# Result sums, second-layer matmuls, three close groups, full-width indirect transfers and a second output bank: one bundle of moves in a fused GNN and expert kernel

**Profile.** One profiled execution on the slowest core, in us unless ns is written; L12 is line 12 of the kernel. 1 busy time (PEld: TensorE's weight loads), 2 busy tenths in 40 slices (PEclk: granted clock), 3 DMA queues, 4 the chain that ended last, 5 costly groups with the idle time before them and its releaser, 6 DMA issues.

```text
span 1958.7 us, 30719 instructions
## 1 busy us (share of the span) xinstructions
PE 1349.8 (69%) x6292; PEld 1012.9 (52%) x6292; DVE 1125.2 (57%) x3291; ACT 969.8 (50%) x2701; POOL 1089.4 (56%) x1086
## 2 busy tenths in 40 slices
PE   6813776765777677767677777677757766787765
PEld 4602444443655555555555555455545555566654
DVE  7332545555656565666565656666556656557553
ACT  3602444443655564555554555556545645556532
POOL 2165555665565565666656566656665656542352
PEclk9855556665878897878877878788878878789988
DMA  9354533334443544454544545454445444663463
GB/s 203 95 159 135 149 103 109 109 104 124 118 137 107 151 127 130 128 147 130 143 116 125 151 122 151 128 149 136 136 123 150 125 135 121 158 116 98 123 165 107
DMA packets 177052, 256.85 MB, mean 131 GB/s; under 512 B 47928, under 2 KB 137298, under 8 KB 176842
## 3 DMA queue, kind: packets, MB, share of 16 engines
q0 software_dynamic: 66048, 137.73, 27.8%
q1 hardware_dynamic: 109719, 116.88, 19.4%
q10 hardware_dynamic: 1106, 0.27, 0.1%
HBM read 195.36 MB, written 59.99 MB: 130 GB/s over the span
## 4 chain that ended last, share of the span: by engine, by line
PE 40%; DVE 17%; issue 15%; another core or an unknown queue 12%; ACT 5%; ACTq 2%; DMA 1%; DVEq 1%; POOL 1%; SPq 0%; POOLq 0%
PE agg_ps L1299 17%; PE ob L1406 7%; PE hb L1395 5%; PE kbank L1259 2%; DVE ring L981 2%; PE ob L1341 2%; ACT acc L1456 2%; DVE oh L918 2%; ACT agg_ps L1459 1%; PE hb L1379 1%; PE ob L1355 1%; PE ob L1321 1%; DVE og L1177 1%; ACTq L686 1%
## 5 line engine op out<-in xcount | busy, mean ns | idle before, releaser
L846 POOL DMA_INDIRECT ring<-table,srcE x832 | 812.0, 976 | 622.8 <-PE agg_ps L1299 326.2
L1299 PE MATMUL agg_ps<-ring,oh 128*128 128x260 f32 x1664 | 658.5, 505 | 161.0 <-ACT agg_ps L1459 53.7
L1456 ACT COPY acc<-agg_ps x831 | 310.2, 373 | 492.4 <-PE agg_ps L1299 248.9
L1299 PEld LDWEIGHTS agg_ps<-ring,oh 128*128 128x128 f32 x1664 | 341.5, 239 | 248.1 <-issue 211.9
L1459 ACT COPY agg_ps<-zc 128x260 f32 x832 | 314.6, 378 | 104.7 <-issue 8.1
L918 DVE TENSOR_TENSOR oh<-kbank,relE 128x512 f32<-128x512 f32 x208 | 142.1, 683 | 251.9 <-remote 109.4
L1406 PE MATMUL ob<-w_sb,hT 128*128 x680 | 226.5, 465 | 82.3 <-issue 53.2
L981 DVE TENSOR_TENSOR ring<-ring,kbank 128x1024 f32<-128x1024 f32 x208 | 244.0, 1215 | 35.9 <-issue 19.0
L1395 PEld LDWEIGHTS hb<-xT,w_now 128*128 128x128 f32 x1360 | 208.5, 222 | 28.4 <-issue 14.9
L1406 PEld LDWEIGHTS ob<-w_sb,hT 128*128 128x128 f32 x680 | 151.1, 232 | 131.1 <-issue 105.1
L1395 PE MATMUL hb<-xT,w_now 128*128 128x128 f32 x1360 | 208.7, 306 | 10.3 <-ACT xT L1484 7.2
(11 more groups left out here) (295 smaller groups left out, 1513.2 us busy)
## 6 DMA issues: line engine op xcount, KB each, us to landing
OT<-relb_d SPq DMA_DIRECT2D x52, 512.0 KB
xg<-xbuck SPq DMA_DIRECT2D x170, 128.0 KB
obuck<-og SPq DMA_DIRECT2D x170, 128.0 KB
ring<-table,srcE POOLq DMA_INDIRECT x832
xbuck<-zrow SPq DMA_DIRECT2D x80, 128.0 KB
y<-in_x_dram SPq DMA_DIRECT2D x50, 125.0 KB
out_dram<-acc SPq DMA_DIRECT2D x50, 125.0 KB
table<-hrow SPq DMA_DIRECT2D x25, 227.5 KB
```

The source lines that it names most:

```text
L846: pool.indirect_dma_start(out=rings[b % RING][:, k, :], out_offset=None, in_=table[:, :], in_offset=bass.IndirectOffsetOnAxis(ap=srcE[:, t ...
L1299: T.matmul(aggf[:, bass.ds(half["at"][k % 8], ROW)], oh[:, (4 * b + q) % OHQ, k % 4, :], rings[b % RING][:, k, :], start=False, stop=True, ...
L1456: A.copy(accf[:, bass.ds(row_of[h][k % 8], ROW)], aggf[:, bass.ds(closed[h][k % 8], ROW)]).then_inc(S["ev"], 1)
```

**Old kernel.**

| what | before |
|---|---|
| time, median of 3 | 1953.86 us |
| the profiled execution: time / span | 1960.5 us / 1958.7 us |
| TensorE busy | 1349.8 us (69%) |
| VectorE busy | 1125.2 us (57%) |
| GpSimd busy | 1089.4 us (56%) |
| ScalarE busy | 969.8 us (50%) |
| mean granted TensorE clock | 0.793 of full |

**Task.**

```python
x = x + gnn(layernorm(x))        # 6250 nodes, 256 features, 100000 edges sorted by dst
x = x + moe(layernorm(x))
# gnn: h = x W per head (4 x 64); e = leaky(a_src.h[src] + a_dst.h[dst]);
#   alpha = exp(e - max over dst) / sum over dst
#   out[dst] = sum(alpha * h[src]); then @ W_out
# moe: router_w -> softmax -> best 2 of 8 experts, weights renormalised
#   out = tokens + sum over the two of weight * (gelu(t @ w1[e] + b1[e]) @ w2[e] + b2[e])
```

**Change tried.** The sum of a block stands 12 slots behind its gathers (4 in the last two phases) where it stood 4 behind; the second layer stands three slots behind gelu in the six phases that step by five slots. Groups 12 to 14 use the close schedule. Scatter and result gathers move 128 rows; the three spare rows carry zeros to spare places or read row 0. In the last phase odd tiles put their output into `ob1`.

```diff
-    xbuck = internal("xbuck", (region[NPH], D))
+    xbuck = internal("xbuck", (region[NPH] + 2 * NB * (P - Q), D))
...
-                    u_ = 16 * (START + 3 * g - 3) + s_ if g < GROUPS - 2 else 16 * (START + 3 * (GROUPS - 3)) + 32 * (g - GROUPS + 2) + c_
+                    u_ = 16 * (START + 3 * g - 3)
+                    if g < GROUPS - 5:
+                        u_ += s_
+                    elif g < GROUPS - 1:
+                        u_ += c_
+                    else:
+                        u_ += c_ - BT
...
-                    out_at[t_] = gelu_at[t_] + 2
+                    out_at[t_] = gelu_at[t_] + (3 if STEP[ph] == 5 else 2)
...
-            fetch_in, sum_in, final_in = by(sums_at), by(sums_at, 4), by(sums_at, 6)
+            late = {j: 12 if phase_of[j // GB] < NPH - 2 else 4 for j in sums_at}
+            fetch_in = by(sums_at)
+            sum_in = by({j: sums_at[j] + late[j] for j in late})
+            final_in = by({j: sums_at[j] + late[j] + 2 for j in late})
+
+            def out_bank(t):
+
+                return ob1 if t >= first_tile[NPH - 1] and t % 2 else ob0
...
-                                pool.indirect_dma_start(out=xbuck[:, :], out_offset=bass.IndirectOffsetOnAxis(ap=posI[0:Q, a, j:j + 1], axis=0),
-                                                        in_=xn[0:Q, i, :], in_offset=None).then_inc(sct, 16)
+                                pool.indirect_dma_start(out=xbuck[:, :], out_offset=bass.IndirectOffsetOnAxis(ap=posI[:, a, j:j + 1], axis=0),
+                                                        in_=xn[:, i, :], in_offset=None).then_inc(sct, 16)
...
-                            pool.indirect_dma_start(out=fin[0:Q, j % 2, a, :], out_offset=None, in_=obuck[ph][:, :],
-                                                    in_offset=bass.IndirectOffsetOnAxis(ap=posO[0:Q, a, j:j + 1], axis=0)).then_inc(cg[j % 2], 16)
+                            pool.indirect_dma_start(out=fin[:, j % 2, a, :], out_offset=None, in_=obuck[ph][:, :],
+                                                    in_offset=bass.IndirectOffsetOnAxis(ap=posO[:, a, j:j + 1], axis=0)).then_inc(cg[j % 2], 16)
...
-                        if t >= 1:
+                        if t >= first_tile[NPH - 1] + 2:
+                            pe.wait_ge(S["og"], t - 1)
+                        elif t >= 1:
                             pe.wait_ge(S["og"], t)
...
-                            m = T.matmul(ob0[:, t % 2 * D:(t % 2 + 1) * D], hT[:, t % 2, f * P:(f + 1) * P], w[:, f, :], start=f == 0, stop=f == KC - 1)
+                            m = T.matmul(out_bank(t)[:, t % 2 * D:(t % 2 + 1) * D], hT[:, t % 2, f * P:(f + 1) * P], w[:, f, :], start=f == 0, stop=f == KC - 1)
```

More of the change, by code:

```diff
@@ L674, in gnn_ffn_kernel @@
                 "on tt oc pj x1 va sq xk tu uh rt lgc dif exr yi tops "
-                "hot rk pos tbl xt xc w1x h1 gl y2 og cb").split()}
+                "spare hot rk pos tbl xt xc w1x h1 gl y2 og cb").split()}
             ld_ffn, sct, pad, out_st = sem("ld_ffn"), sem("sct"), sem("pad"), sem("out_st")
@@ L695, in gnn_ffn_kernel @@
             w1b_v = w1b_sb[:, :].rearrange("p (e k n) -> p e k n", e=NE, k=KC + 1)
-            INIT = 7
+            INIT = 9
             STAGES = [4, 8, 11, 13, 17, 19, 21, 22, 24, 29, 31, 35, 36, 37, 40, 41, 42, 43, 44, 47]
@@ L743, in rows_of_table @@
                 return None if j % 8 else slice(j, min(j + 8, ntile[tile_ph[t]]))
-            LAST = (max(sums_at.values()) + 6) // BT + 1
+            LAST = (max(sums_at.values()) + 14) // BT + 1
             stored = lambda ph, r: 16 * len(range(r, first_tile[ph + 1], 3))
@@ L859, in scatter @@
                         pool.wait_ge(S["xk"], NC_(g))
+                        pool.wait_ge(S["init"], INIT)
                         for i in range(size(g)):
@@ L875, in results @@
                         for a in range(2):
-                            pool.indirect_dma_start(out=fin[0:Q, j % 2, a, :], out_offset=None, in_=obuck[ph][:, :],
-                                                    in_offset=bass.IndirectOffsetOnAxis(ap=posO[0:Q, a, j:j + 1], axis=0)).then_inc(cg[j % 2], 16)
+                            pool.indirect_dma_start(out=fin[:, j % 2, a, :], out_offset=None, in_=obuck[ph][:, :],
+                                                    in_offset=bass.IndirectOffsetOnAxis(ap=posO[:, a, j:j + 1], axis=0)).then_inc(cg[j % 2], 16)
+                    gp.iota(posI[:, :, :], pattern=[[(P - Q) * NB, 2], [P - Q, NB]], base=region[NPH] - Q, channel_multiplier=1).then_inc(S["spare"], 1)
                     for it in range(-RING, LAST):
@@ L1176, in result @@
                         dve.wait_ge(S["y2"], t + 1)
-                        v.tensor_tensor(og[:, t % 3, :], ob0[:, t % 2 * D:(t % 2 + 1) * D], expert_at[t][:, KC * D:WB], ALU.add).then_inc(S["og"], 1)
+                        v.tensor_tensor(og[:, t % 3, :], out_bank(t)[:, t % 2 * D:(t % 2 + 1) * D], expert_at[t][:, KC * D:WB], ALU.add).then_inc(S["og"], 1)
                     def both(j):
@@ L1220, in _ @@
                     v.memset(zrow[:, :], 0.0).then_inc(S["init"], 1)
+                    v.memset(xn[:, :, :], 0.0).then_inc(S["init"], 1)
+                    v.memset(posO[:, :, :], 0).then_inc(S["init"], 1)
+                    dve.wait_ge(S["spare"], 1)
                     dve.wait_ge(S["init"], INIT)
```

**Forecast.** For most of the span no engine is full; the time is the waits that jobs sharing in-order streams impose on each other. Gains of 9, 7, 4, 2 and 2 us less 6 lost make 18 us: 1936 us, between 1912 and 1957.

**Outcome.** The kernel now needs 1.9% more time.

The changed kernel took 1996.44 us (median of ten runs, 1985.32 to 2004.16) and the kernel before, in ten runs beside it, 1958.84 us: a ratio of 1.0187, with a 95% interval of 1.0157 to 1.0217. It is 1.9% slower, where 1% faster was forecast. The profiled execution took 1997.15 us with a span of 1995.4 us; its mean granted TensorE clock is 0.776, before 0.793.

A forecast was written before the change was run, and what follows sets the result against it.

The forecast's parts named there:

- the fourth: Scatters and result gathers of 128 rows: some 50 us of GpSimd time may go, only end transfers count, 2 us gain.
- the later sums: VectorE's 25.7 us of waits for gathered results: eight more slots should cover them, partly slack; 9 us gain.
- the later second layer: TensorE's 131.1 us idle ahead of second-layer loads: one slot more in six phases hides late gelus; 7 us gain.
- Two banks: Last phase, second matmul of a pair: eviction wait goes, at most 0.5 us for each of 11 tiles; 4 us gain.
- Close groups: Expert tiles of phases 6 and 7 cannot start earlier, only their tables are ready sooner; 2 us gain.
- 6 us of loss in the tail: Phase 6 result gather waits for a sum behind the last table on VectorE; last scatter stands behind it; 6 us lost.
- The rival that was named: Later sums, closer stages hold last scatter and edge work some 30 us, waits were slack; near 1970 us; slower given 0.11.

**Why the prediction was wrong.**

The prediction was 1936 us, 1912 to 1957, and faster; measured were 1996.44 us, 1.87% slower (1.57 to 2.17).

**The step that failed** is the fourth: that faster transfers of 128 rows free some 50 us of GpSimd time, of which, since GpSimd waits 326.2 us for TensorE, only the transfers at the end count, with 2 us of gain. The free time was sized rightly (51.6 us less busy). That the rest of it counts for nothing was wrong: the 128-row transfers are the main cause of the slowdown. With the 125-row transfers put back the bundle took 1.0025 of the kernel before (0.9993 to 1.0056) instead of 1.0187; the 128-row transfers alone, in the kernel before, cost 1.08% (0.66 to 1.51). The runs point to the pace: with the transfers left at 128 rows and GpSimd held by small fills for the quarter of a microsecond that it had gained on each, the bundle took 1.0039 (1.0015 to 1.0064), and with all the fills behind the last transfer of a row 1.0017 (0.9986 to 1.0047). So the extra rows and their spread do not cost what was lost, unless the fills win time by themselves; no run put fills into the kernel before.

**How an engine that is not the bottleneck costs time when it gets faster** is shown only in part. The gathers of edge rows stand behind the scatters and result gathers in GpSimd's stream. Held less, GpSimd comes to them sooner, and its runs of transfers have fewer breaks. GpSimd's wait for TensorE goes with the time: 296 to 326 us in the kernel before and in the three that lose least (the one with the 125-row transfers back and the two with the fills behind all transfers), 357 to 410 us in all the others. But its own work differs by 52 us at most (1037.8 to 1089.4 us busy), so a longer execution must show up as its waiting: this wait tells that time was lost, not why. A candidate for the path are stops of ScalarE, many of which end 2 to 3 us after the last transfer of a run without a break. Its waits of over 5 us between two evacuations, from 400 us on, add up to 149 us in the kernel before, 234 with the 128-row transfers alone, 249 in the changed kernel, and 188 to 204 in the three that lose least. Against it, the moments in which TensorE, VectorE and ScalarE all stand for over 2 us are longest in total in two of the kernels that lose least (91.1 us with the 125-row transfers back and 96.3 us with a fill behind each transfer, 69.3 in the changed kernel). So that the stops are the path by which the pace costs is not shown. What holds TensorE's results up during them stays open, and so does whether a break in the run or the later start of the row gathers is what helps: the fills give both.

**The waits taken away were slack.** Nine microseconds were counted for the later sums and seven for the later second layer. The waits went (25.7 to 8.0 us, and 131.1 to 60.2 us of TensorE idle time), the time did not fall: with the 125-row transfers back, the four other parts together took 1.0025 of the kernel before (0.9993 to 1.0056), where they had been given 16 of the 18 us. The sums put back at four slots doubled VectorE's wait, from 8.0 to 15.4 us, and the bundle was not shown to be slower for it (1.0130, 1.0062 to 1.0198). A wait in one in-order stream that ends before another stream needs its result has no price. The chain that ended last in the kernel before said nearly as much: the wait for gathered results stands on it twice,

```profile
1624.72 4.50 DMA fin<-obuck,posO
...
1949.76 4.22 DMA fin<-obuck,posO
```

and the second lies at the end, where the sums stayed at four slots. At most 4.5 of the 9 us had a place on the chain.

**Two banks.** The gap behind an output went as said, from 0.98 to 0.23 us where nothing else came between, but the last eleven outputs took 25.4 us against 27.1: 1.7 us instead of 4. The later sums of earlier phases had moved among these tiles, where an output waited for an eviction behind two of them, and a stop of 3.69 us without a known releaser fell there too.

**Close groups.** They were given 2 us of gain in phases 6 and 7 and 6 us of loss in the tail. The tail lost nothing: the lag behind the kernel before was 38.0 us at the last batch of edge tiles and 36.7 at the end. Some loss stands where the groups themselves run: batches 36 to 48 took 423.3 us, with the wide schedule back 415.2, before 399.3. The stages, closer together, were taken to cost nothing there. Whether they do is not shown: these are single executions, and with the wide schedule back the whole took 1.0101 (1.0031 to 1.0170).

**The rival that was named**, later sums and close stages costing some 30 us while the waits were slack, had the second half right. Of the first half the runs show no part clear of noise, and the transfers, which carry most of the loss, were not in it; that it named 1970 us, nearer to the 1996.44 us measured than the forecast, is in part luck.

What is not settled: the later sums, the later second layer and the close groups each won back something by the middle of the interval when put back alone in the bundle (1.0101 to 1.0130 against 1.0187), and with the transfers that is more than the whole loss. The intervals overlap that of the bundle, so it is not shown that the costs depend on each other; with the 125-row transfers those three and the second bank together cost 0.25%, within the noise.

**What to carry to other kernels.**

When a change makes an engine faster that is mostly waiting, ask what stands behind the faster work in its stream, when that will now go out, and whom it meets there; waits of 326 us in all say that the engine has time, not that its timing is free. A cheap test for pace is to give the time back with small fills and leave the rest alone; the same fills in the kernel before would be its control, which is missing here. And before a wait is priced, look for it in the chain: 71 us of idle time ahead of the second layer and 18 us of waits for results went away here without a gain that the measured time shows.

**What the runs showed of the hardware.**

- An indirect transfer of 125 rows of 1 KB held GpSimd for 1.21 to 1.25 us (means by line, kernel before), one of 128 rows for 0.97 to 0.99 us (changed kernel), with 0.30 us to the next in both. The Trainium skill, page "DMA: Bandwidth & Descriptors", section "Why a DMA increments its semaphore by 16 and not by 1", says that a transfer takes the largest number of DMA engines up to 16 that divides the row counts of both its sides, which for 125 is 5. The trace agrees: its packet records have 30 packets of 4096 bytes and 5 of 1024 per 125-row transfer, which is five shares of 25 rows, beside 66 of 16 bytes, and 32 of 4096 per 128-row transfer. The even spread did not make the kernel faster: with the 128-row transfers alone it took 1.0108 of the kernel before.
- Under one run of 16 indirect transfers without a break, in the changed kernel, a completion of TensorE's matmuls, as its semaphore shows it, came 14 us after their recorded start (recorded 765.51 us, semaphore 779.46 us), and ScalarE, VectorE and the DMA queue of SyncE then went on within 0.1 us of each other (779.58 to 779.67 us), 2.8 us after GpSimd's last transfer.
- The granted clock fell with the bundle: from 480 to 1700 us its mean is 0.82 before and 0.78 after. Over the whole records the lower level, 1.2 GHz, was granted for 814.5 us before and 896.2 us after, and the same matmuls were busy for 1361.4 us instead of 1349.8. The clock is not what the 128-row transfers cost: alone in the kernel before they took 1.08% more time, with a granted clock of 0.793 in the profiled execution, as before, and the lower level for 42% of the record in both (825.7 us against 814.5).
